# Gated cross-attention and soft mixture of experts: low parts, squares and norms of mu moved between engines and steps

## What was changed

The low parts of mu groups 1, 2 and 3 are all made by GpSimd; VectorE makes none. The squares of group 3 move from turn 9 to turn 8 of ScalarE's loop, while its high parts stay in turn 9. The norms of group 2 and their clamp move from turn 7 to turn 6. GpSimd's own order is changed around these: half of the last W1 group's low parts go behind the root of group 1, and one W2 split goes behind the folding of group 3's squares.

```diff
@@ GpSimd
             sum_squares(1)
-            for k in range(KD // 2, KD):
+            for k in range(KD):
                 low_mu(pool, nc.gpsimd, 1, k)
             split_w2(0)
-            for k in range(KD):
+            for k in range(KD // 2):
                 low_w1(pool, nc.gpsimd, 3, k)
             mu_root(1)
+            for k in range(KD // 2, KD):
+                low_w1(pool, nc.gpsimd, 3, k)
             split_w2(1)
             sum_squares(2)
-            for k in range(KD // 2, KD):
+            for k in range(KD):
                 low_mu(pool, nc.gpsimd, 2, k)
             mu_root(2)
-            for e in range(2, 6):
+            for e in range(2, 5):
                 split_w2(e)
             sum_squares(3)
-            for k in range(KD // 2, KD):
+            split_w2(5)
+            for k in range(KD):
                 low_mu(pool, nc.gpsimd, 3, k)
             split_w2(6)
             mu_root(3)
@@ ScalarE, expert loop
-                    if i in (4, 9):
+                    if i in (4, 8):
                         square_mu(i // G + 1, k)
                     if i in (5, 9):
                         high_mu(i // G + 1, k)
@@ VectorE, expert loop
-                if i in (7, 11):
-                    clamp_mu(i // G + 1)
+                if i == 11:
+                    clamp_mu(3)
                 if i >= LAG and not late:
                     low_z(i - LAG)
                 scale_logits(i)
@@
                     low_e(i - 1)
-                if i == 7:
-                    for k in range(KD // 2):
-                        low_mu(dve, nc.vector, 2, k)
-                if i == 3:
-                    clamp_mu(1)
+                if i in (3, 6):
+                    clamp_mu(i // 3)
@@
-                if i in (1, 10):
-                    for k in range(KD // 2):
-                        low_mu(dve, nc.vector, i // G + 1, k)
@@ TensorE, expert loop
-                if i in (7, 11):
-                    mu_norms(i // G + 1)
+                if i == 11:
+                    mu_norms(3)
                 if i >= LAG and not late:
                     combine(i - LAG)
                 logits(i)
                 if i >= 1:
                     turn_e(i - 1)
-                if i == 3:
-                    mu_norms(1)
+                if i in (3, 6):
+                    mu_norms(i // 3)
```

## The computation

```
x = x + tanh(g_xattn) * einsum('emk,enk->emn', fp8_blocks(layernorm(x)), fp8_blocks(ctx))
u = layernorm(x) * gamma + beta
logits  = einsum('bnd,des->bnes', l2norm(u) * scale, l2norm(mu, axis=0))
slot_in = einsum('bnd,bnes->besd', u, softmax(logits over n))
h       = gelu(einsum('besd,edh->besh', slot_in, W1) + b1)
slots   = einsum('besh,ehd->besd', h, W2) + b2
out     = x + tanh(g_ffn) * einsum('bsd,bns->bnd', slots, softmax(logits over e,s))
```

## Baseline

| what | value |
|---|---|
| time, median of 3 runs | 200.46 us (200.22 to 201.1) |
| the profiled execution's own time | 201.06 us |
| its span on the slowest core (core 1) | 199.3 us |
| spans of the 8 cores | 196.2 to 199.3 us |
| TensorE matmul busy | 180.6 us (91%) |
| VectorE busy | 125.6 us (63%) |
| ScalarE busy | 106.8 us (54%) |
| GpSimd busy | 98.3 us (49%) |
| low parts of mu on GpSimd (line 271) | 10, mean 1347 ns |
| TensorE share of the chain that ended last | 62% |
| VectorE share of that chain | 14%, of it 3% in line 271 |

### Its profile

One profiled execution on the slowest core, in us unless ns is written; L12 is line 12 of the kernel. 1 busy time (PEld: TensorE's weight loads), 2 busy tenths in 40 slices (PEclk: granted clock), 3 DMA queues, 4 the chain that ended last, 5 costly groups with the idle time before them and its releaser, 6 DMA issues.

```text
span 199.3 us, 2615 instructions; the slowest of 8 cores (196.2 to 199.3 us)
## 1 busy us (share of the span) xinstructions
PE 180.6 (91%) x854; PEld 137.9 (69%) x854; DVE 125.6 (63%) x272; ACT 106.8 (54%) x221; POOL 98.3 (49%) x99
## 2 busy tenths in 40 slices
PE   4698868996996999999899999999998999989993
PEld 2243346555764887888688778888886888879772
DVE  2889993976438332269979684736278367678423
ACT  4488696937644126636468931335963227754320
POOL 2249896510528920967548353031893333204770
PEclk9999999999997899999999999999999999999999
DMA  5969990000000054100440251120103101112112
GB/s 153 290 177 305 352 300 12 3 0 0 0 0 0 0 210 143 72 0 0 164 155 0 53 217 58 47 53 0 56 0 105 49 13 47 53 53 54 54 54 105
DMA packets 5663, 16.98 MB, mean 85 GB/s; under 512 B 642, under 2 KB 642, under 8 KB 4626
## 3 DMA queue, kind: packets, MB, share of 16 engines
q1 hardware_dynamic: 5648, 16.81, 26.7%
q10 hardware_dynamic: 2, 0.00, 0.0%
HBM read 16.29 MB, written 0.52 MB: 84 GB/s over the span
## 4 chain that ended last, share of the span: by engine, by line
PE 62%; DVE 14%; ACT 11%; issue 5%; POOL 3%; DMA 3%; SPq 1%; ACTq 0%; DVEq 0%
PE bank_logits L976 21%; PE bank_acc L976 11%; PE bank_slots L976 7%; PE bank_turn L976 4%; PE bank_slots L1113 3%; PE bank_slots L1018 3%; DMA mu_squares<-ctx_w 3%; DVE wts_lo L271 3%; PE bank_turn L1098 2%; ACT eT L547 2%; PE bank_z L976 2%; POOL wts_lo L265 2%; PE bank_z L1018 2%; ACT wts_hi L509 2%; DVE wts_hi L807 2%
## 5 line engine op out<-in xcount | busy, mean ns | idle before, releaser
L374 POOL TENSOR_SCALAR w_hi<-w_raw 128x512 fp32r<-128x512 f32 x16 | 10.4, 648 | 38.3 <-PE bank_acc L976 37.8
L265 POOL TENSOR_TENSOR wts_lo<-wts_raw,wts_hi 128x512 fp32r<-128x512 f32 x16 | 21.5, 1364 | 3.6 <-ACT wts_hi L509 3.6
L554 ACT ACTIVATE e_hi<-bank_turn 128x512 fp32r<-128x512 f32 x16 | 9.5, 595 | 24.3 <-PE bank_turn L1098 24.3
L976 PE MATMUL bank_logits<-uT_hi,wts_hi 128*128 128x512 f32 x56 | 22.3, 399 | 0.0
L976 PE MATMUL bank_logits<-uT_hi,wts_lo 128*128 128x512 f32 x56 | 21.9, 392 | 0.0
L976 PE MATMUL bank_logits<-uT_lo,wts_hi 128*128 128x512 f32 x56 | 21.9, 391 | 0.0
L376 POOL TENSOR_TENSOR w_lo<-w_raw,w_hi 128x512 fp32r<-128x512 f32 x16 | 20.7, 1294 | 1.3
L271 POOL TENSOR_TENSOR wts_lo<-wts_raw,wts_hi 128x512 fp32r<-128x512 f32 x10 | 13.3, 1347 | 14.4 <-ACT wts_hi L509 14.4
L509 ACT ACTIVATE wts_hi<-wts_raw 128x512 fp32r<-128x512 f32 x32 | 18.2, 618 | 0.0
L1113 PE MATMUL bank_slots<-y_parts,e_hi 128*128 128x256 f32 x64 | 16.5, 335 | 0.0
L752 DVE TENSOR_TENSOR l_scaled<-bank_logits,inv_bc 128x512 f32<-128x512 f32 x14 | 9.6, 686 | 10.8 <-PE bank_logits L976 10.8
(11 more groups left out here) (194 smaller groups left out, 473.7 us busy)
## 6 DMA issues: line engine op xcount, KB each, us to landing
wts_raw<-w SPq DMA_DIRECT2D x4, 1024.0 KB, 12.7
wts_raw<-mu SPq DMA_DIRECT2D x4, 1024.0 KB, 5.8
w_raw<-w SPq DMA_DIRECT2D x16, 256.0 KB, 2.7
mu_squares<-ctx_w SPq DMA_DIRECT2D x4, 256.0 KB, 5.8
b_bc<-b SPq DMA_DIRECT2D x4, 256.0 KB, 12.0
x_own<-x SPq DMA_DIRECT2D x2, 256.0 KB, 6.3
gam_bet<-gains SPq DMA_DIRECT2D x1, 512.0 KB, 12.3
x_rest<-x SPq DMA_DIRECT2D x2, 256.0 KB, 16.2
```

Source lines behind the costliest of these rows:

```text
L265: eng.tensor_tensor(wts_lo[:, place, cols], wts_raw[:, place, cols], wts_hi[:, place, cols].bitcast(F32), ALU.subtract).then_inc(w1_lo_don ...
L374: nc.gpsimd.tensor_scalar(w2_hi[:, e % W2_SLOTS, :], w2_raw[:, e % 2, :], 1.0, 1.0, ALU.mult, ALU.mult).then_inc(w2_hi_done, 1)
L976: ins = nc.tensor.matmul(dst, a, c, start=start and n == 0, stop=stop and n == len(passes) - 1, skip_group_check=not check)
```

## On the chip

The kernel now needs 0.78% less time.

The changed kernel took 198.84 us (median of 10 runs, 197.83 to 200.0) where the kernel before took 200.49 us beside it (10 runs, 199.65 to 201.1): ratio 0.9922, 95% interval 0.9903 to 0.9941, so 1.6 us or 0.8% faster.

What follows compares the result with a forecast made beforehand. TensorE was taken to set the loop's pace, its idle waits bounding the gain: 200.46 - 0.86 - 0.92 - 0.20 = 198.48, plus 0.2 us for new small waits, gives 198.7 us, 8 times in 10 between 197.7 and 200.3.

Steps and rivals of the forecast that it cites:

- The premise that the idle rows, about 2.3 us in all, are the most the loop can give: Expert loop, 82 to 176 us: TensorE sets the pace, idle only about 2.3 us, which caps the gain.
- the three terms: TensorE waits in the expert loop forecast to end: minus 0.86, minus 0.92 and minus 0.20 us.
- The first wait: Before the turn of expert 2's exponentials: removing 3.47 us of VectorE work ahead of the logits' scaling saves 0.86 us.
- The second wait: Before turn 11's combine: 2.38 us fewer low parts and gelu about 2 us sooner ready group 3's clamp, saving 0.92.
- The third wait: Around turn 7: the clamp of group 2 comes a turn sooner, saving 0.20 us.
- The wait for which nothing was counted: Around turn 7: 0.29 us hanging on a gelu and two table loads that stay; no gain counted.
- GpSimd has room: Six more low parts of about 1.35 us each fit, with about 0.9 us to spare before turn 6's norms.
- The reserve of 0.2 us for new small waits: Added back to the summed time of 198.48 us for new small waits, giving 198.7 us.
- The collision named as the strongest way to the other side: GpSimd's longer runs beside VectorE's short copies: two or three collisions add 1 us each, ending about 201.5; slower had chance 0.07.

## Review

### Why the prediction was right, and which of its terms were off

**Main cause.** The kernel became faster because two waits of TensorE in the expert loop ended, one of about 1.0 us in turn 3 and one of about 1.05 us net in turn 11, and a smaller one of about 0.5 us in turn 7. Over the stretch of the loop (from VectorE's first scaling of logits to TensorE's turn of the last expert's exponentials), which took 92.5 us on every core before and 90.1 us after on the cores that did not wait for a load, each move alone gave: group 1's low parts 1.0 us, group 3's low parts 1.05, group 2's low parts 0.0. All three together left 90.35 to 90.60 us on the cores without an extra wait before turn 7's logits. The earlier norms gave the 0.5, of which a new collision took 0.2 back. What counted was which work lay ahead of a wait: group 2's 1.82 us of VectorE work moved for nothing (ratio 1.0008, 0.9981 to 1.0035).

**The premise that the idle rows, about 2.3 us in all, are the most the loop can give.** This failed: the loop gave up to 2.44 us (92.50 to 90.06) and still had 0.24 and 0.20 us of idle rows. Each row is shorter than what its wait costs, as the three terms below show.

**The first wait (group 1's low parts ahead of expert 2's scaling).** Right in mechanism: VectorE's scaling of those logits came right behind their last matmul after the change, and the wait was gone. Mis-sized: 0.86 us was taken from the idle row, the move alone gave 1.0 us at full clock. The idle row counts from the modelled end of the matmul before, while a next matmul without a wait starts 0.16 us before that end.

**The second wait (the clamp of group 3).** Right that it ends. The prediction gave two reasons, 2.38 us of low parts and the squares 2 us sooner, and used both; the runs show that either one alone ends it (ratios 0.996 and 0.9947, stretch minus 1.05 us each), so the earlier squares bought nothing beside the low parts. Size: 0.92 forecast; 1.16 by the starts, less about 0.1 for a new wait of 0.20 us before the expand of the same turn.

**The third wait (the clamp of group 2).** Right that a clamp one turn sooner ends it, and the term most mis-sized: 0.20 forecast, 0.5 us measured when only the norms were put back a turn (90.06 to 90.56 us). Between the turn and the combine the row shows 0.20 us, the starts 0.86 us where 0.36 is normal.

**The wait for which nothing was counted (gelu and exponential in turn 7).** Right: 0.29 us before; 0.22 to 0.38 us on the eight cores after.

**GpSimd has room.** Right for the work that was added. The 0.9 us said to be left between the folding of group 2's squares and the norms held on the four cores that did not wait for the load (folding done 0.92 to 0.94 us before the norms), and shrank to 0.17 us on core 1:

```profile
104.66 2.41 POOL L362 TENSOR_TENSOR mu_squares<-mu_squares 128x1024 f32<-128x1024 f32 x1 [2.05 <-ACT mu_squares L527]
107.15 1.29 POOL L363 TENSOR_TENSOR mu_squares<-mu_squares 128x512 f32<-128x512 f32 x1
108.40 5.20 POOL L271 TENSOR_TENSOR wts_lo<-wts_raw,wts_hi 128x512 fp32r<-128x512 f32 x4
```

The folding ended at 108.44 us and TensorE began the norms at 108.61; the four low parts in a row were no one's wait. What the sum left out is that GpSimd's new order put other work beside VectorE's copies (see the collision below).

**The reserve of 0.2 us for new small waits.** Right that they come, too small: on every core about 0.1 us before the expand of turn 11 and 0.2 us before the logits of turn 6, and on some cores more. Because TensorE reached turn 4 about 1 us sooner, ScalarE asked for mu group 2 sooner, on four of the eight cores before its load had landed. Core 1, and then core 2, after the change, ScalarE's squares of group 2:

```profile
102.39 2.19 ACT L527 ACTIVATE mu_squares<-wts_raw 128x512 f32<-128x512 f32 x4 [0.66 <-DMA wts_raw<-mu]
```

```profile
99.58 2.19 ACT L527 ACTIVATE mu_squares<-wts_raw 128x512 f32<-128x512 f32 x4
```

The load is issued when the logits of turn 3 are done, ahead of the wait that ended, so it starts no sooner than before: 9.9 to 10.0 us into the stretch on all cores, before and after. ScalarE asked for it 16.7 to 16.8 us into the stretch instead of 17.8. But the load itself also took longer, 6.0 to 7.5 us from issue to landing on the eight cores, where it took 4.6 to 6.1 before; had it landed as before, by 16.1 us, no core would have waited. On the full-clock cores of all runs it took 4.6 to 6.7 us with group 1's low parts on VectorE and 5.6 to 7.5 with them on GpSimd. Why is not known.

The delay of the squares runs on through the exponentials, VectorE's slot means and the logits scaled by it: core 1 waited 0.24 us before the logits of turn 7, core 2 did not, and their stretches were 90.70 and 90.06 us. The kernels with only a part of the change show the same pair: counted over them and the changed kernel, all six cores whose squares waited 0.43 us or more for the load also waited 0.24 to 0.57 us before those logits, of five with 0.22 to 0.39 us one did (0.19 us), and of the cores with 0.20 us or less none. None of the eight cores of the kernel before waited for that load. No run moved the load, so the link is read from traces only.

**Why a loop that lost 2.4 us shows as 1.6 in time.** The metric is the slowest core. In the profile of after that was core 1, which was last into the loop and had the longest of the four waits for the load: its stretch gave 1.80 us, not 2.4. (Its whole span fell by 2.3 us, from 199.3 to 197.0; the other 0.5 came from the start and the tail, which also differ that much between cores.) That is one execution; that the slowest core of the timed runs was such a core was not seen, and the interval of the ratio (1.2 to 1.9 us) leaves room for other causes. So that 198.7 us came so close to 198.84 was partly luck: the three terms, 1.98 us, were 0.46 short of what the loop gave without a wait for the load, and the slowest core of the profile lost 0.64 to that load.

**The collision named as the strongest way to the other side.** The fear was that VectorE's short copies beside GpSimd's longer runs add 1 us of waiting each, up to 201.5 us. The collisions are real, but cost 0.2 us. The one that costs is beside a W2 low part that GpSimd's new order moved: VectorE's copy of expert 4's eT took 0.84 us instead of the 0.28 that it took with all low parts moved and GpSimd's old order kept, and TensorE's logits of turn 6 came 0.2 us late on all eight cores. No idle row shows it, since 0.2 us is about the overlap; the distance of the starts does (0.27 us instead of 0.06). The collision with the folding was there already and cost nothing that the traces show. VectorE, changed kernel, core 1:

```profile
107.25 1.47 DVE L812 TENSOR_TENSOR wts_lo<-eT,wts_hi 128x256 fp32r<-128x256 f32 x1
...
112.94 1.21 DVE L846 TENSOR_TENSOR h_lo<-h_raw,h_hi 128x512 fp32r<-128x512 f32 x1
114.15 0.29 DVE L810 CAST wts_hi<-eT 128x256 fp32r<-128x256 f32 x1
```

The low part of expert 5's eT took 1.46 to 1.48 us beside the folding on all eight cores, before and after, where most others take 0.43. New is h's low part beside mu's (1.21 us, 0.68 before). It ended at 114.15 us, 0.12 after the exponential whose copy VectorE makes next, and TensorE waited for neither. The Trainium skill, GPSIMD Engine Reference, "Specifications", says that GpSimd shares its SBUF interfaces with VectorE and contends with VectorE instructions in a two-port mode or with two SBUF inputs; the trace agrees: this low part reads two SBUF tiles, while the low parts of e, which read PSUM and one SBUF tile, stayed at 0.67 to 0.69 us.

### What to carry to other kernels

Price a change of engine by the waits of the busiest engine that end with it, not by the microseconds moved, and price each wait by the distance of the matmul starts against the same pair without a wait: the idle row is short by the overlap, 0.16 us or more, and a wait of 0.2 us may not be shown as idle at all. Where two edits aim at one wait, only one of them pays. Ask also what will now be asked for sooner: here a load that had been in time on all cores was late by up to 0.66 us on some, though its own longer time had a part in it. And look at what a new order of one engine's work puts beside another engine's: 1.6 us later, one W2 low part cost 0.2 us.

### What the runs showed of the hardware that was not expected

The value of removing a VectorE wait depends on TensorE's clock. In the four runs with a single move, four cores of one die (two in the run of group 2's low parts) were granted 0.81 of the clock for about 15 us from the start of the loop on (0.83 as the mean of 80 to 97 us), with TensorE busy throughout. There the 512-column matmuls started 0.26 us apart instead of 0.23 and the 0.86 us wait did not exist. The loop took 0.5 to 1.0 us longer than on the full-clock cores of the same run, and 1.9 us longer in the run that had moved group 1's low parts. Moving those changed nothing on such a core (93.34 and 92.97 us without, 93.39 to 93.53 with, 93.87 with a wait for the load), while moving group 3's, whose turn ran at full clock, still gave 0.5 to 1.1 us (92.25 to 92.48).

The level is neither of the clock's two levels, 1.2 and 2.4 GHz. The Trainium skill, TensorE: Matmul & The Clock Gate, "Seeing it yourself", tells of a peak-current limit that takes a whole die to 13/16 of the clock and holds it while the load lasts. The 0.81 agrees with that ratio. The holding does not agree: with group 1's low parts moved, core 0 was granted 1.00 from 97 to 180 us with TensorE busy for 80.54 of the 83 us, and all eight cores of the kernels before and after ran the loop at 1.00. In the run of group 2's low parts only two of the four cores show the lower level, each on its own time axis, so whether the whole die had it at one moment is left open, and what set it off was not tested.
